# Weighing expert results on ACT and adding them on GpSimd, in place of DVE's fused weighted addition

### What does this kernel compute?

```python
logits = flat @ Wr.T
weights, ids = jax.lax.top_k(logits, 2)
weights = jax.nn.softmax(weights, axis=-1)
router_weights = jnp.zeros((N, 8)).at[rows, ids].add(weights)
h = jnp.einsum('nc,efc->nef', flat, W1)
val, gate = (h[..., :256], h[..., 256:])
act = val * jax.nn.silu(gate)
expert_outputs = jnp.einsum('nef,ecf->nec', act, W2)
out = jnp.einsum('nec,ne->nc', expert_outputs, router_weights)
...
x = x + _L0_xattn_ref(_layernorm(x), ctx_1024, ...)
x = x + _L0_ffn_ref(_layernorm(x), ...)          # the experts
x = x + _L1_xattn_ref(_layernorm(x), ctx_1024, ...)
x = x + _L1_ffn_ref(_layernorm(x), ...)          # ternary weights, gelu
```

### Which lines change?

ACT multiplies the four tiles of an expert's result by their routing weights and writes them to one of two new buffers `weighed`; GpSimd adds the whole 128x512 buffer to `x2` in one instruction. DVE's `add_expert` goes. TensorE's waits for a free bank are now for ACT's weighing. In GpSimd's order the additions of experts 0, 1 and 2 stand ahead of `w1_rest` of experts 5, 6 and 7, and the layer-norm root of the second sequence moves behind `w1_rest(6)`. ACT weighs expert `g` after the silu of chunk `2g + 5`, and experts 14 and 15 after the loop, ahead of the table load for the softmax. Some steps of the first sequence's next layer norm move one or two chunks later.

```diff
@@ -165,6 +165,7 @@
         route = per_half("route", [P, TILES, EXPERTS])
         att0_keep = [sb("att0_keep_0", [P, P + 2 * KV_COLS]), sb("att0_keep_1", [P, 2 * KV_COLS])]
         x2 = per_half("x2", [P, TILES, C])
+        weighed = [sb(f"weighed_{i}", [P, TILES, C]) for i in range(2)]
         xn3T = [sb("xn3T", [P, N_TOK])] * B
         s_max = per_half("s_max", [P, TILES])
         s_shift = [sb("s_shift", [P, TILES, CTX])] * B
@@ -243,7 +244,7 @@
         route_ready = sem("route_ready")
         gate_ready, val_ready = sem("gate_ready"), sem("val_ready")
         silu_ready, gated_ready = sem("silu_ready"), sem("gated_ready")
-        expert_done, x2_added = sem("expert_done"), sem("x2_added")
+        expert_done, weighed_ready, x2_added = sem("expert_done"), sem("weighed_ready"), sem("x2_added")
         xn3T_ready, score_ps_ready, s_shift_ready, s_exp_ready = (
             sem("xn3T_ready"), sem("score_ps_ready"), sem("s_shift_ready"), sem("s_exp_ready"))
         probsT_ps_ready, probsT_ready = sem("probsT_ps_ready"), sem("probsT_ready")
@@ -331,6 +332,15 @@
                 nc.gpsimd.tensor_tensor(w1_lo[:, e, :], w1_raw[:, e % RAW, :], w1_hi[:, e, :].bitcast(f32),
                                         ALU.subtract).then_inc(w_lo_ready, 1)
 
+            def add_expert(g):
+
+                h, e = divmod(g, EXPERTS)
+                pool.wait_ge(weighed_ready, g + 1)
+                if e:
+                    pool.wait_ge(x2_added, g)
+                nc.gpsimd.tensor_tensor(x2[h][:, :, :], weighed[g % 2][:, :, :], x2[h][:, :, :] if e else x1[h][:, :, :],
+                                        ALU.add).then_inc(x2_added, 1)
+
             def ff_round(h, c):
                 pool.wait_ge(gelu_ready, FF1_CHUNKS * h + c + 1)
                 nc.gpsimd.tensor_scalar(gelu_hi[h][c][:, :], gelu[h][c][:, :], 1.0, 0.0, ALU.mult, ALU.add).then_inc(gelu_hi_ready, 1)
@@ -349,10 +359,17 @@
             w1_rest(3)
             q_root(2)
             w1_rest(4)
-            rstd(ln0(2, 1))
-            for e in range(5, EXPERTS):
-                w1_rest(e)
-            rstd(ln1(0, 0))
+            for g in range(B * EXPERTS):
+                add_expert(g)
+                if g == 0:
+                    w1_rest(5)
+                if g == 1:
+                    w1_rest(6)
+                    rstd(ln0(2, 1))
+                if g == 2:
+                    w1_rest(7)
+                if g == 8:
+                    rstd(ln1(0, 0))
             for k in (1, 2):
                 rstd(ln1(k, 0), *PARTS[k][1:])
             rstd(ln1(0, 1))
@@ -462,6 +479,18 @@
                     act.wait_ge(gated_ready, n - SG + 1)
                 nc.scalar.activation(silu_g[n % SG][:, :], gate_ps[n % 2][:, :], ACT.Silu).then_inc(silu_ready, 1)
 
+            def weigh_expert(g, tiles=range(TILES)):
+
+                h, e = divmod(g, EXPERTS)
+                act.wait_ge(route_ready, h + 1)
+                for t in tiles:
+                    act.wait_ge(expert_done, 2 * g + (1 if g == B * EXPERTS - 1 and t < TILES // 2 else 2))
+                    if g >= 2:
+                        act.wait_ge(x2_added, g - 1)
+                    last = nc.scalar.activation(weighed[g % 2][:, t, :], expert_bank(g, t)[:, t * P:(t + 1) * P], ACT.Copy,
+                                                scale=route[h][:, t, e:e + 1])
+                last.then_inc(weighed_ready, 1)
+
             def xn3_columns(k):
                 h, t0, t1 = PARTS[k]
                 copy_T(xn3T[h][:, part_cols(k)], part_turn_ps[k][:, 0:(t1 - t0) * P], ln1(k, 0), xn3T_ready)
@@ -532,6 +561,8 @@
             keep_att0()
             for n in range(B * CHUNKS):
                 silu(n)
+                if n % CHUNKS_PER_EXPERT == 1 and n >= 5:
+                    weigh_expert(n // CHUNKS_PER_EXPERT - 2)
                 if n == 0:
                     route_tanh(0)
                 if n in (1, 3, 5, 7, 9):
@@ -543,8 +574,10 @@
                     route_tanh(1)
                 if n == 14:
                     abs_sums()
-                if n == 24:
+                if n == 25:
                     xn3_columns(0)
+            weigh_expert(B * EXPERTS - 2)
+            weigh_expert(B * EXPERTS - 1)
             nc.scalar.preload_act_table_set("exp_and_others")
             softmax_exp(0)
             read_probsT(0)
@@ -735,19 +768,6 @@
                 nc.vector.tensor_tensor(gated[n % SW][:, :], val_ps[n % 2][:, :], silu_g[n % SG][:, :],
                                         ALU.mult).then_inc(gated_ready, 1)
 
-            def add_expert(g):
-
-                h, e = divmod(g, EXPERTS)
-                dve.wait_ge(route_ready, h + 1)
-                for t in range(TILES):
-                    dve.wait_ge(expert_done, 2 * g + (1 if g == B * EXPERTS - 1 and t < TILES // 2 else 2))
-                    if e:
-                        dve.wait_ge(x2_added, TILES * (g - 1) + t + 1)
-                    nc.vector.scalar_tensor_tensor(out=x2[h][:, t, :], in0=expert_bank(g, t)[:, t * P:(t + 1) * P],
-                                                   scalar=route[h][:, t, e:e + 1],
-                                                   in1=x2[h][:, t, :] if e else x1[h][:, t, :],
-                                                   op0=ALU.mult, op1=ALU.add).then_inc(x2_added, 1)
-
             def thresholds():
 
                 dve.wait_ge(abs_ps_ready, 1)
@@ -765,7 +785,7 @@
 
             def x2_sums(k):
                 h, t0, t1 = PARTS[k]
-                dve.wait_ge(x2_added, TILES * (EXPERTS * (h + 1) - 1) + t1)
+                dve.wait_ge(x2_added, EXPERTS * (h + 1))
                 ln_sums(x2[h], ln1(k, 0), t0, t1)
 
             def softmax_shift(k):
@@ -845,8 +865,6 @@
             route_top(0)
             for n in range(B * CHUNKS):
                 hidden(n)
-                if n % CHUNKS_PER_EXPERT == 1 and n >= 3:
-                    add_expert(n // CHUNKS_PER_EXPERT - 1)
                 if n == 0:
                     route_weights(0)
                 if n == 3:
@@ -873,16 +891,15 @@
                     ternary(0)
                 if n == 18:
                     ternary(1)
-                if n == 19:
+                if n == 21:
                     x2_sums(0)
-                if n == 20:
+                if n == 21:
                     ln_var_sum(ln1(0, 0))
-                if n == 22:
+                if n == 23:
                     ln_end(x2[0], ln1(0, 0))
-                if n == 26:
+                if n == 27:
                     softmax_shift(0)
             softmax_sum(0)
-            add_expert(B * EXPERTS - 1)
             A, Z = 1, 2
             (A0, A1), (Z0, Z1) = PARTS[A][1:], PARTS[Z][1:]
             x2_sums(A)
@@ -1060,13 +1077,13 @@
                 if g == 0:
                     pe.wait_ge(att0_kept, 2)
                 if g >= 2:
-                    pe.wait_ge(x2_added, TILES * (g - 1))
+                    pe.wait_ge(weighed_ready, g - 1)
                 if h == 0:
                     pe.wait_ge(w2_in[e], 16)
                 pe.wait_ge(gated_ready, CHUNKS_PER_EXPERT * (g + 1))
                 for t in range(TILES):
                     if g == B * EXPERTS - 1 and t == TILES // 2:
-                        pe.wait_ge(x2_added, TILES * g)
+                        pe.wait_ge(weighed_ready, g)
                     for c in range(CHUNKS_PER_EXPERT):
                         last = nc.tensor.matmul(expert_bank(g, t)[:, t * P:(t + 1) * P],
                                                 gated[(CHUNKS_PER_EXPERT * g + c) % SW][:, t * P:(t + 1) * P],
@@ -1107,7 +1124,7 @@
 
                 pe.wait_ge(x3_ready, TILES * (h + 1))
                 if h == 0:
-                    pe.wait_ge(x2_added, TILES * B * EXPERTS)
+                    pe.wait_ge(weighed_ready, B * EXPERTS)
                 else:
                     pe.wait_ge(xn4_lo_ready, 1)
                 for t in range(TILES):
@@ -1192,10 +1209,10 @@
                     router(1)
                 if n == 15:
                     ternary_sum()
-                if n == 23:
+                if n == 24:
                     pe.wait_ge(logits_read, 2)
                     ln_T(side1, ln1(0, 0))
-                if n == 25:
+                if n == 26:
                     pe.wait_ge(abs_ps_ready, 1)
                     scores(0)
             expert_down(B * EXPERTS - 1)
```

### What did one profiled run look like?

How to read it: one execution, slowest core, us unless ns; L and a number is a source line. 1 busy time by engine, 2 the same in 40 slices (tenths; PEclk the granted TensorE clock), 3 DMA queues, 4 the chain that set the end, 5 groups by cost and what they waited for, 6 DMA issues and landing times.

```text
span 131.8 us, 2230 instructions
## 1 busy us (share of the span) xinstructions
PE 121.4 (92%) x746; PEld 104.2 (79%) x746; DVE 92.3 (70%) x322; ACT 53.2 (40%) x110; POOL 31.2 (24%) x40
## 2 busy tenths in 40 slices
PE   7998997999999959999999999999999699999780
PEld 6387976989889849898899889899889589977330
DVE  0858789484669947578659977636754987887990
ACT  3559353764423502427222311512317113679402
POOL 1435813312420093000000030000000040347940
PEclk9999999999999999999999999999999999999997
DMA  4998210123000000000000000000000000000004
GB/s 139 292 357 317 70 52 0 30 95 107 12 5 2 0 0 0 2 5 0 0 0 0 0 5 0 0 0 2 0 5 0 0 0 0 0 5 0 0 0 159
DMA packets 3468, 5.48 MB, mean 42 GB/s; under 512 B 385, under 2 KB 1665, under 8 KB 3458
## 3 DMA queue, kind: packets, MB, share of 16 engines
q1 hardware_dynamic: 3456, 5.34, 12.4%
q10 hardware_dynamic: 2, 0.00, 0.0%
HBM read 4.82 MB, written 0.52 MB: 41 GB/s over the span
## 4 chain that ended last, share of the span: by engine, by line
PE 73%; DVE 9%; ACT 5%; DMA 4%; issue 3%; POOL 2%; SPq 1%; ACTq 0%; DVEq 0%
PE expert_ps L1071 21%; PE gate_ps L1036 6%; PE val_ps L1036 6%; PE gate_ps L1039 6%; PE gate_ps L1037 6%; PE val_ps L1039 6%; PE val_ps L1037 6%; DMA w_raw<-w 4%; DVE first_lo L810 2%; DVE last_lo L810 2%; PE gate_ps L931 2%; PE val_ps L931 1%; ACT ln_out L485 1%; PE side L924 1%; DVE ln_stats L581 1%
## 5 line engine op out<-in xcount | busy, mean ns | idle before, releaser
L463 ACT ACTIVATE silu_g<-gate_ps 128x512 f32<-128x512 f32 x32 | 19.1, 598 | 46.6 <-PE gate_ps L1039 41.9
L1071 PEld LDWEIGHTS expert_ps<-w_sb,gated 128*128 128x128 f32 x256 | 30.9, 191 | 1.8 <-DVE x L746 0.6
L1071 PE MATMUL expert_ps<-w_sb,gated 128*128 128x128 f32 x256 | 31.2, 275 | 0.4 <-DVE x L746 0.4
L735 DVE TENSOR_TENSOR gated<-val_ps,silu_g 128x512 f32<-128x512 f32 x32 | 22.0, 689 | 11.0 <-PE val_ps L1039 10.6
L314 POOL TENSOR_TENSOR ln_rstd<-ln_var,neg_half_power 128x2 f32<-128x2 f32 (+1 forms) x12 | 10.2, 853 | 78.9 <-DVE ln_var L588 78.8
L746 DVE SCALAR_TENSOR_TENSOR x<-expert_ps,route,x 128x128 f32<-128x128 f32 x56 | 15.9, 344 | 11.2 <-PE expert_ps L1071 7.5
L1036 PE MATMUL gate_ps<-xn_hi,w_lo 128*128 128x512 f32 x32 | 13.9, 436 | 1.4 <-issue 1.4
L1036 PE MATMUL val_ps<-xn_hi,w_lo 128*128 128x512 f32 x32 | 12.6, 394 | 0.0
L1039 PE MATMUL gate_ps<-xn_lo,w_hi 128*128 128x512 f32 x32 | 12.6, 393 | 0.0
L1037 PE MATMUL gate_ps<-xn_hi,w_hi 128*128 128x512 f32 x32 | 12.6, 392 | 0.0
L1039 PE MATMUL val_ps<-xn_lo,w_hi 128*128 128x512 f32 x32 | 12.5, 392 | 0.0
(11 more groups left out here) (208 smaller groups left out, 191.9 us busy)
## 6 DMA issues: line engine op xcount, KB each, us to landing
w_raw<-w SPq DMA_DIRECT2D x8, 256.0 KB, 4.3
w_sb<-w SPq DMA_DIRECT2D x8, 128.0 KB, 4.2
x_in<-x SPq DMA_DIRECT2D x2, 256.0 KB, 3.3
tw_raw<-ternary_w SPq DMA_DIRECT2D x1, 512.0 KB, 5.7
small<-pack SPq DMA_DIRECT2D x1, 334.0 KB, 3.1
small<-pack SPq DMA_DIRECT2D x1, 274.5 KB, 4.9
out<-q_six SPq DMA_DIRECT2D x1, 256.0 KB, 2.0
out<-q_six SPq DMA_DIRECT2D x2, 128.0 KB, 2.0
```

The lines of the kernel that those rows point to most:

```text
L463: nc.scalar.activation(silu_g[n % SG][:, :], gate_ps[n % 2][:, :], ACT.Silu).then_inc(silu_ready, 1)
L735: nc.vector.tensor_tensor(gated[n % SW][:, :], val_ps[n % 2][:, :], silu_g[n % SG][:, :], ALU.mult).then_inc(gated_ready, 1)
L1071: last = nc.tensor.matmul(expert_bank(g, t)[:, t * P:(t + 1) * P], gated[(CHUNKS_PER_EXPERT * g + c) % SW][:, t * P:(t + 1) * P], w2_sb[:, ...
```

### What were the times without the change?

| what | value |
|---|---|
| median of 3 runs | 133.89 us (133.86 to 134.92) |
| the profiled execution | 133.61 us, of which the profile's span is 131.8 us |
| TensorE (PE) busy | 121.4 us, 92% |
| VectorE (DVE) busy | 92.3 us, 70% |
| ScalarE (ACT) busy | 53.2 us, 40% |
| GpSimd (POOL) busy | 31.2 us, 24% |
| mean granted TensorE clock | 0.993 of full |

### Did it help?

Slower: a run takes 2.5% more time than it did.

| | kernel before | changed kernel |
|---|---|---|
| median | 133.94 us (133.86 to 134.92) | 137.31 us (136.45 to 138.01) |
| ratio | | 1.0254, 95% interval 1.0212 to 1.0295 |
| the profiled execution, its span | 133.61 us, 131.8 us | 136.62 us, 134.8 us |
| DVE, ACT, POOL busy | 92.3, 53.2, 31.2 us | 77.4, 69.7, 51.9 us |

The change makes the kernel 2.5% slower.

A forecast was written before the change was run, and what follows sets the result against it. The prediction took TensorE as the limit inside the expert loop, with a price at the loop's end. From 133.9 us, less 1.4 for the vanished wait, plus 2.4 for the later exponential, it forecast 134.9 us, range 133.7 to 136.2.

The forecast's parts named there:

- The loop gains 1.4 us, because GpSimd makes the weight remainder of expert 5 ahead of a layer-norm root: At expert 5 in the loop, TensorE's 1.41 us wait should vanish as GpSimd makes that remainder some 8 us earlier: -1.4 us.
- Relieving DVE in the loop gives nothing, and ACT and GpSimd have room for the work: In the loop, removing DVE's additions gains nothing; GpSimd's 1.25 us additions and ACT's weighing fit an expert's 4.5 us on TensorE.
- The exponential ends later and delays the transposes by 2.4 us: After the loop, two 1.3 us weighings precede table load and exponential; the probabilities' transposes start near 106.0, not 103.62 us: +2.4 us.
- From there on everything moves by as much as the transposes, so that the end costs 2.4 us: Behind the exponential, DVE's row sums and next layer norm move as far as the transposes; the sum takes +2.4 us.
- The way to a faster kernel, a weighing of a tile in under 0.25 us: At the end, ACT's cheaper weighing adds only 1.4 us, which the vanished wait pays for: 133.6 us; no separate chance given.

### Why was the prediction wrong?

The prediction was 134.9 us, 1.0 us more than the kernel before, within 133.7 to 136.2 us; the kernel takes 137.31 us. The main cause of the measured loss is ACT's order at the end of the expert loop: the softmax's table load and exponential stand behind the weighings of the last two experts, TensorE waits 2.49 us for the exponential, and its clock then falls to half. With the load and the exponential alone moved ahead of those weighings the kernel took 133.78 us, 3.5 us less.

- **The loop gains 1.4 us, because GpSimd makes the weight remainder of expert 5 ahead of a layer-norm root: right.** TensorE's wait of 1.41 us there is gone, and the products of expert 14 start 1.40 us earlier. With GpSimd's order alone changed in the kernel before, the remainders of experts 5 and 6 ahead of the root, it took 132.18 us, with DVE still doing every addition.
- **Relieving DVE in the loop gives nothing, and ACT and GpSimd have room for the work: right.** With fourteen experts on ACT and GpSimd and the last two on DVE the kernel took 132.92 us, 0.74 us above the kernel with GpSimd's order alone changed; DVE starts expert 14 there 0.69 us later, most of it a wait for GpSimd's addition where the two ways meet.
- **The exponential ends later and delays the transposes by 2.4 us: right in kind, a little small.** Net of the gain in the loop the forecast put the start of the transposes at 106.0 - 1.4 = 104.6 us; the trace has 104.87 us. A weighing was cheaper than forecast, 1.14 us for an expert and not 1.3, but ACT waited 0.73 us for the second half of the last expert, which TensorE may write only when ACT has weighed the expert before it. The forecast had the two weighings back to back, in 2.6 us; with that wait they took 3.0.
- **From there on everything moves by as much as the transposes, so that the end costs 2.4 us: wrong, and this is the step that failed.** It took the work behind the wait at its old lengths. Net of the loop's 1.40 us, the transposes of the probabilities moved by 2.65 us in the trace, but the next transposes behind them by 4.35 us (by medians the end cost 5.13 us, 137.31 - 132.18). TensorE's granted clock was at 0.50 from about 107 to 110 us; the eighteen warming passes (products of ones whose result nobody uses) that stand ahead of the next transposes took 3.38 us in place of 2.17. With ten idle products put into the wait, and nothing else changed, the transposes started at 104.83 us, where they did without the products, the clock stayed at 1.00, and the kernel took 134.96 us, 2.35 us less: this is what the forecast left out. That 134.96 is so near the forecast's 134.9 is in part luck, as two misses cancel: by medians the loop gained 1.75 us and not 1.4, and the end at the full clock cost 2.78 us and not 2.4.
- **The way to a faster kernel, a weighing of a tile in under 0.25 us: it did not come, and its sum was too kind.** A tile took 0.285 us on average. At 0.25 us the eight weighings would have been 0.6 us shorter than forecast, so the end would still have cost 1.8 us and not 1.4.

By medians the steps are: 133.93 us, less 1.75 for GpSimd's order (132.18 with it alone), plus 2.78 for the last two experts' weighing ahead of the exponential at the full clock (134.96 - 132.18), plus 2.35 for the clock (137.31 - 134.96). They are differences taken one after the other, so they add up by construction. The 2.78 us are not the exponential's place alone: with the exponential moved ahead the kernel, at 133.78 us, is still 1.60 us above 132.18. Of the clock's part 1.7 us are seen in the traces. The other part goes with two of the changed kernel's four runs, which took 138.0 us at a mean granted clock of 0.975 and not 0.985. A hundredth of 136 us is 1.4 us, which fits a slow stretch that is longer by 2.7 us at half the clock; no trace of such a run was read, so this is argued and not shown. The mean clock alone does not say where it fell: in the traces of all four experiments it also fell for some 3 us between about 15 and 20 us, where it mattered little: they start expert 14's second products at 97.96 to 98.26 us, the changed kernel, whose trace has no such fall, at 98.00. With the exponential moved ahead, two runs at a mean clock of 1.000 took 133.60 us and those at 0.983 to 0.987 took 133.72 to 134.29, so such an early fall could explain 0.975 but hardly 1.5 us.

DVE's next layer norm would have been late without the exponential as well, though less. With GpSimd's order alone changed the layer norm began at 103.00 us. In the changed kernel it began at 105.57 us, behind the row sums of the exponential, although GpSimd had ended the last addition at about 104.4 us. With the exponential moved ahead it began at 105.52 us, now because of GpSimd's addition: the expert's way through two engines, one after the other, is the second limit, and why that kernel does not reach 132.18 us. With the last two experts on DVE again, and the load and the exponential ahead of them, it took 132.92 us.

### What carries over to other kernels?

When work moves to an engine that is idle on average, look at what that engine's queue holds behind the new work: here 56 weighings were nearly free in the loop, and the last eight brought the loss, most of it because a table load and an exponential that TensorE needed stood behind them. Price a new wait of TensorE that is followed by little work, as this one of 2.49 us, twice: once for its length and once for what may follow at half the clock. A few idle products in the wait, 2.4 us of them here, tell the two apart and give the second back. When a change reorders a queue besides moving work, time the reordering alone: here it held all of the gain.

### What did the runs show of the hardware?

The clock did not fall in the wait but some 2 us after TensorE was at work again: the wait ended at 104.87 us, the windows read 1.00 up to 106 us, 0.87 to 107 us and 0.50 after it, and one more wait, of 0.68 us, lay between. A wait of 1.41 us in the loop of the kernel before left the clock at 1.00, and so did waits of 1.15 and 0.75 us in the kernel with the exponential moved ahead. The Trainium skill's page "TensorE: Matmul & The Clock Gate", section "What's actually happening", states that half the clock is the default and that activity releases it; the trace agrees, with 0.50 after the wait and 0.92 again in the window from 110 us, once TensorE worked without a break.

One fall came without a wait, and a fall does not come in every execution. With GpSimd's order alone changed, the trace lists no wait of TensorE from 5 to 16 us, and the clock still fell near 14.9 us, some 1.7 us into products of a single column (128x1), and read 0.50 from 15 to 18 us. The trace of the kernel before, with the same instructions up to there, reads 1.00.

The exponential began at 104.36 us, as the table load of 1.28 us from 103.07 us ended. The Trainium skill's page "ScalarE: Activation LUTs", section "What ACT_TABLE_LOAD costs", gives about 1283 ns for the load, which agrees, and a drain of about 1380 ns with it, which this trace does not show: the last weighing ended at 103.05 us, and weighing, load and exponential follow one another without a gap, so the load's price here is 1.28 us.
